# Window attention and a mixture of experts in one pipeline: the turned gates and six routing steps take an earlier place

## The diff under test

On VectorE, routing steps 12 to 14 are issued ahead of the score bias, so that six steps (9 to 14) stand there, and five (15 to 19) behind the token variance; and gate product 5 is issued ahead of the maxima of the next strip's first pair. On TensorE the gates' turn stands directly behind the residual's turn, ahead of the second turn of probabilities (or of the turn of x planes that stands there in slots that take). On ScalarE the copy of the turned gates stands ahead of the keys' second half. No operation is added, removed or resized.

```diff
--- before.py
+++ after.py
@@ -536,12 +536,11 @@
                     turn_probs(j, 0, work)
                 if mixing:
                     residual(j - 3, 1 - p)
+                    turn_gates(j - 3)
                 if work.take:
                     take(work.batch, *work.take, 0, j)
                 elif attending:
                     turn_probs(j, 1, work)
-                if mixing:
-                    turn_gates(j - 3)
                 if routing_on:
                     turn_tokens(j - 2)
                 if mixing:
@@ -707,12 +706,12 @@
                     copy_k(j + 1, 1 - p, 0)
                 if attending:
                     copy_probs(j, 0)
+                if mixing:
+                    copy_turned_gates(j - 3)
                 if projecting:
                     copy_k(j + 1, 1 - p, 1)
                 if work.take:
                     take(work.batch, *work.take, 0, B_T[:, :])
-                if mixing:
-                    copy_turned_gates(j - 3)
                 if routing_on:
                     copy_tokens(j - 2)
                 if projecting:
@@ -980,13 +979,13 @@
             def slot(j, p, work, on):
                 projecting, attending, outputting, routing_on, mixing = stages(on)
                 if mixing:
-                    routing(j - 3, 9, 11)
+                    routing(j - 3, 9, 14)
                 if attending:
                     bias(j, 1)
                 if routing_on:
                     token_variance(j - 2)
                 if mixing:
-                    routing(j - 3, 12, 19)
+                    routing(j - 3, 15, 19)
                 if outputting:
                     reciprocals(j - 1)
                 if attending:
@@ -1011,10 +1010,10 @@
                     bias(j + 1, 0)
                 if outputting:
                     normalise(j - 1)
+                if mixing:
+                    gate(j - 3, 1 - p, 5)
                 if projecting:
                     maxima(j + 1, 0)
-                if mixing:
-                    gate(j - 3, 1 - p, 5)
                 if outputting:
                     add_input(j - 1, 1 - p)
                 if mixing:
```

## What the kernel has to compute

```python
x = x + conv_ref(ln_c(x), Wq, bq, Wkv, bkv, rel_bias, Wproj, bproj)
# conv_ref: softmax attention in windows of 8x8 positions, 4 heads of 16, with a relative bias
#   attn = softmax((q * dh**-0.5) @ k.T + bias);  out = (attn @ v) @ Wproj + bproj
t = to_tokens(x)                       # 64 channels a token
t = t + ffn_ref(ln_t(t), router_w, router_b, expert_w, expert_b)
# ffn_ref: router_probs = softmax(t @ router_w + router_b) over 8 experts; the top 2, renormalised,
#   weigh the two experts' outputs t @ expert_w[e] + expert_b[e]
x = from_tokens(t, x)
```

## Baseline

| | before |
|---|---|
| median of 3 runs | 1396.92 us (1395.99 to 1397.34) |
| profiled execution | 1397.41 us |
| span of its trace | 1395.6 us |
| TensorE matmul busy | 1208.6 us (87%) |
| VectorE busy | 1161.0 us (83%) |
| ScalarE busy | 877.3 us (63%) |
| GpSimd busy | 880.6 us (63%) |
| mean granted TensorE clock | 0.986 of full speed |
| chain that ended last | PE 45%, DVE 27%, issue 12%, ACT 10%, DMA 4% |

### One profiled run, no edit

One profiled execution on the slowest core, in us unless ns is written; L12 is line 12 of the kernel. 1 busy time (PEld: TensorE's weight loads), 2 busy tenths in 40 slices (PEclk: granted clock), 3 DMA queues, 4 the chain that ended last, 5 costly groups with the idle time before them and its releaser, 6 DMA issues.

```text
span 1395.6 us, 47420 instructions
## 1 busy us (share of the span) xinstructions
PE 1208.6 (87%) x19715; PEld 786.3 (56%) x19840; DVE 1161.0 (83%) x2476; ACT 877.3 (63%) x1617; POOL 880.6 (63%) x758
## 2 busy tenths in 40 slices
PE   4288999988999999988999999998899999999985
PEld 3266565555566656555555655665565555665541
DVE  7738888888888888888888888889888888888875
ACT  5356676666666667666666766765766666666642
POOL 0246776765766677685666667777666666666642
PEclk9979999999999999999999999999999999999998
DMA  6003332321222333332122323322222222222221
GB/s 176 16 11 72 86 84 67 86 64 41 57 64 67 69 86 78 73 71 60 46 56 64 85 67 85 87 64 56 57 49 64 56 65 62 50 58 57 64 63 38
DMA packets 95552, 91.52 MB, mean 66 GB/s; under 512 B 26797, under 2 KB 62253, under 8 KB 95342
## 3 DMA queue, kind: packets, MB, share of 16 engines
q1 hardware_dynamic: 95342, 88.49, 27.3%
HBM read 36.03 MB, written 17.83 MB: 39 GB/s over the span
## 4 chain that ended last, share of the span: by engine, by line
PE 45%; DVE 27%; issue 12%; ACT 10%; DMA 4%; POOL 1%; SPq 1%; DVEq 0%; POOLq 0%; ACTq 0%
PE bank_y L521 11%; DVE t_g L978 8%; PE bank_s L405 7%; PE bank_s L379 6%; DVE mx L870 5%; PE bank_o L433 5%; PE bank_p L448 4%; DVE sums L808 4%; ACT k_m L641 3%; PE bank_t L420 3%; DVE prob L863 3%; PE bank_p L510 3%; ACT g_t L689 2%; PE bank_g L510 2%; PE bank_t L389 2%
## 5 line engine op out<-in xcount | busy, mean ns | idle before, releaser
L1070 POOL TENSOR_TENSOR prob<-prob,mx 128x512 f32<-128x512 f32 x256 | 261.6, 1043 | 92.5 <-DVE mx L870 92.5
L521 PE MATMUL bank_y<-t_g,w_exp 128*64 128x512 f32 x1024 | 267.1, 616 | 18.1 <-DVE t_g L978 17.2
L1092 POOL TENSOR_TENSOR t_g<-t_t,g_copy 128x512 f32<-128x512 f32 x128 | 165.3, 1291 | 176.2 <-ACT g_copy L693 176.2
L661 ACT ACTIVATE prob<-prob 128x512 f32<-128x512 f32 x256 | 161.0, 629 | 148.1 <-POOL prob L1070 146.4
L665 ACT ACTIVATE prob_t<-bank_t 128x512 f32<-128x512 f32 x256 | 152.6, 596 | 146.3 <-PE bank_t L420 146.3
L863 DVE TENSOR_TENSOR prob<-bank_s,rel 128x1024 f32<-128x1024 f32 x128 | 156.6, 1223 | 82.1 <-PE bank_s L405 82.0
L1082 POOL TENSOR_TENSOR ln<-ln,mhalf 128x8 f32<-128x8 f32 x64 | 105.0, 1640 | 158.5 <-DVE ln L906 158.5
L420 PEld LDWEIGHTS bank_t<-idn,prob 128*128 128x128 f32 x1024 | 110.7, 144 | 146.2 <-issue 115.9
L420 PE MATMUL bank_t<-idn,prob 128*128 128x128 f32 x1024 | 168.6, 288 | 25.2 <-ACT prob_t L665 19.6
L978 DVE TENSOR_TENSOR t_g<-t_t,bank_p 128x512 f32<-128x512 f32 x256 | 173.7, 679 | 4.0 <-PE bank_p L510 3.9
L405 PEld LDWEIGHTS bank_s<-k_m,q_t 32*64 32x64 f32 x4096 | 114.6, 136 | 72.8 <-issue 69.2
(11 more groups left out here) (111 smaller groups left out, 2369.6 us busy)
## 6 DMA issues: line engine op xcount, KB each, us to landing
t_t<-t_rout SPq DMA_DIRECT2D x256, 128.0 KB, 3.7
x_in<-in_x SPq DMA_DIRECT2D x68, 256.0 KB, 3.5
r_b<-recip_rows SPq DMA_DIRECT2D x64, 256.0 KB
out_y<-y_out SPq DMA_DIRECT2D x128, 128.0 KB, 2.5
r_in<-sum_b SPq DMA_DIRECT2D x64, 16.0 KB
recip_rows<-r_out SPq DMA_DIRECT2D x64, 16.0 KB, 1.4
gate_sel<-in_sel SPq DMA_DIRECT2D x1, 512.0 KB
rel<-in_relb SPq DMA_DIRECT2D x1, 256.0 KB
```

The costliest lines, as they stand in the source:

```text
L521: mm(B_Y[C * a:C * a + C, :], w_exp[:, pair, :], t_g[:, (2 * pair + a) % TG, :], start=False, stop=(pair == MIXES // 2 - 1), skip_group_ch ...
L661: A(prob[:, i], prob[:, i], ACT.Exp).then_inc(p_ready.sem, 1)
L1070: G.tensor_tensor(sc, sc, mx[:, i, :].unsqueeze(2).broadcast_to([P, 2 * HEADS, NTOK]), ALU.subtract).then_inc(s_shifted.sem, 1)
L1092: G.tensor_tensor(t_g[:, u % TG, :], t_t[:, p, u % 2, :], g_copy[:, n % 2, :], ALU.mult).then_inc(tg_pool.sem, 1)
```

## On the chip

The kernel now needs 1.7% less time.

The changed kernel took 1374.06 us (median of 4 runs, 1371.55 to 1376.19), the kernel before 1397.13 us beside it (1395.99 to 1400.48). The ratio is 0.9832, with a 95% interval of 0.9804 to 0.9860: it is 23 us faster, 1.7%.

The account below looks back on a forecast made before the run. No engine was taken as full; a loop of waits through VectorE and TensorE set the time. Savings of 34 x 0.35 + 24 x 0.45 = 23 us gave 1374 us, range 1361 to 1391.

Parts of the forecast that it names:

- Three steps fit ahead of the bias: VectorE, ahead of the score bias: routing steps 12 to 14, about 0.8 us, just fit into its 0.85 us wait.
- The gates' turn fits in TensorE's hole: TensorE, ahead of the second turn of probabilities: routing ends early enough for turning the gates within its 0.46 us wait.
- my case for slower: Routing ends after TensorE is free, delaying its later turns: 0.25 us in each of 58 slots, 1411 us; chance 0.09.
- Plain slots: VectorE, ahead of the first gate product: 0.35 us gained in each of about 34 plain slots.
- Slots with planes: VectorE, ahead of the first gate product: 0.45 us of a 0.98 us wait gained in each of 24 slots.
- 34 other slots: The count of plain slots, about 34, each given 0.35 us for VectorE's wait ahead of the first gate product.
- my sum: Whole loop: 34 x 0.35 us plus 24 x 0.45 us, given as 23 us saved.
- Gate product 5: Issued ahead of the maxima, it takes away TensorE's 0.25 us wait ahead of the gate matmul that needs it.

## Review

### Why the prediction was right, and where its terms were off

**The outcome and its main cause.** I had predicted 1374 us, and the kernel took 1374.06 us. The main cause is that VectorE's first gate product comes sooner behind the score bias, and that TensorE is not made late by it: 6.06 us instead of 6.88 us in a slot that also takes planes of x, 6.04 us instead of 6.53 us in a plain one. Over 60 slots this stretch fell from 407.4 to 372.2 us, while the rest of the loop back to the next bias did not shrink (806.3 and 813.3 us). The chain behind it has four links: end of routing, gates' turn on TensorE, its copy on ScalarE, gate matmul. Parts of the change put back, one kernel each, show that every link is needed (medians over the 24 slots that take planes and the 24 plain ones; the ratio is to the kernel before):

| kernel | ratio | planes: first product, slot | plain: first product, slot |
|---|---|---|---|
| before | 1 | 6.88, 20.81 us | 6.53, 19.20 us |
| whole change | 0.9832 | 6.06, 20.01 us | 6.04, 18.78 us |
| ScalarE's copy put back | 0.9973 | 6.88, 20.82 us | 6.06, 19.07 us |
| gates' turn and copy put back | 1.0012 | 6.88, 20.81 us | 6.54, 19.26 us |
| routing steps 12 to 14 put back | 0.9997 | 6.21, 20.74 us | 6.20, 19.20 us |
| gate product 5 put back | 0.9839 | 6.16, 20.11 us | 6.10, 18.77 us |

With routing steps 12 to 14 put back behind the token variance the first product comes sooner all the same, and the time is that of before: there the rest of the loop grew by as much (806.3 to 834.0 us), because TensorE and ScalarE had stood for the end of routing.

**Three steps fit ahead of the bias.** I had said that steps 12 to 14 fill VectorE's 0.85 us wait for the scores. They do: in a plain slot the last of them starts at 1055.08, takes 0.23 us, and the bias starts at 1055.39 with no wait. Routing ends 3.54 us behind the bias instead of 4.37 us. Filling this wait is worth nothing by itself: with the gates' turn and copy put back, the bias still had no wait, and the time was that of before.

**The gates' turn fits in TensorE's hole.** I had said that it goes into TensorE's idle 0.46 us ahead of the second turn of probabilities. It does, and that turn still starts 4.34 us behind the bias. With the three routing steps put back it does not fit: TensorE then waited 0.52 us for the end of routing in the slot read, and the turn behind it came later. That was the mechanism of my case for slower, routing that ends after TensorE is free. At that size it cancelled the gain (1399.23 against 1400.08 us), and did not make the kernel slower.

**Plain slots: the term was a little small.** I had counted 0.35 us a slot, the idle time ahead of the first gate product in one slot's row, and no more, since the maxima ahead of it wait for the transfer of the sums. Bias to bias fell by 0.42 us in the median (19.20 to 18.78 us), and the first gate product moved up by 0.49 us. The mechanism held: the reciprocals came 4.48 us behind the bias in the median both before and after, and the changed kernel's product follows the maxima without a wait. The size was off, because in the slot read the reciprocals ran 4.75 us behind the bias (1043.43 less 1038.68) and hid part of the wait for the gate matmul: 0.35 us there, 0.62 us in the median of the plain slots. One slot's wait was read as every slot's.

**Slots with planes: the term was too small by a third.** I had counted 0.45 us of the 0.98 us, since TensorE would limit the rest. It did not: bias to bias fell by 0.80 us in the median, and the 24 slots fell by 16.5 us, 0.69 us each, against my 10.8 us. VectorE runs from the first gate product to the next bias in 13.94 us with hardly a wait, and TensorE's waits there in the slot before were waits for VectorE (0.22 us for a gate product, 0.64 us of a weight load for the normalised output, 0.25 us for gate product 5), which fits TensorE's having moved up with it.

**The count, and the luck in the sum.** I had given 0.35 us to 34 other slots, 11.9 us. There are 36, which together fell by 11.6 us: 24 plain ones by 9.4 us, 3 that only sum squares by 1.4 us, and 9 with the statistics' steps by 0.8 us, nearly nothing. So the 60 slots fell by 28.2 us in the profiled executions, against 22.7 us in my sum. That the medians differ by 23.1 us all the same is in part luck: filling and draining took 2.4 us more, and the profiled execution of the changed kernel, 1371.55 us, was the fastest of its four, 2.5 us below their median.

**Gate product 5.** I had said that gate product 5 ahead of the maxima takes away a wait of TensorE of 0.25 us, and had not put it into the sum. With that product put back behind the maxima alone the kernel took 1377.73 us (ratio 0.9839 against 0.9832). A likely reason is in the trace: in the changed kernel the experts' last matmuls wait 0.19 us for gate product 7 (1053.21), which stands behind the addition of the input, and VectorE does the same work ahead of that addition in either order.

**Which engine counted.** TensorE has the highest matmul busy share before (87% against VectorE's 83%), and giving it back its 0.25 us wait cost nothing that could be measured. But the loop runs through both: with the three routing steps put back it was TensorE's delay that took the gain away. The Trainium skill, page "Perfetto Trace Analysis", section "Identifying the Most-Contended Engine", says to work first on the engine with the highest occupancy, and to judge TensorE not by its matmul busy time but, among others, by that of its weight loads. Those are 56% here, so by that rule VectorE is the engine to look at. The runs agree in part: the time came from a wait of VectorE, but filling another wait of VectorE, the 0.85 us ahead of the bias, brought nothing by itself. The Trainium skill, same page, section "Optimization Strategy", says to find that engine's gaps, see what ends each, and make that start sooner; VectorE's wait for the gate matmul (49.9 us in all before, 15.7 us after) and the matmul's for ScalarE's copy (37.3 us before, none listed after) are such a chain, and the time came from there.

### What to carry to other kernels

In a loop of in-order engines, measure each event from one fixed event of the slot (here the bias): the stretch in which the difference lies is the one that counts, and what does not change there is not worth a term. A chain across several engines has to be moved up link by link; one link left at its place (here one copy, 1.4% of the time) can hold all of the gain in part of the slots. Then check that no engine is made late behind that event, as the stretch behind it can grow by what the first one lost. Read a wait in several slots before it becomes a term, and count the slots of each kind.

### What was not expected

- Putting a link back leaves little or nothing of the gain: with the copy, the three routing steps, or the gates' turn and the copy back, the kernel took 1395.7, 1399.23 and 1402.19 us, beside 1400.08 us before. With all links moved and only gate product 5 back it took 1377.73 us.
- A wait that was removed reappeared as a wait for the transfer of the sums (17.5 us before, 67.7 us after), with no loss of time, as the reciprocals come 4.48 us behind the bias in the median of both kernels. VectorE now has 0.95 us idle ahead of them in a plain slot, and since the first gate product follows them and the maxima without a wait, an even earlier gates' chain could hardly move it up. Whether an earlier transfer of the sums would was not tried.
- With steps 12 to 14 late and the gates' turn early, the first gate product came 0.7 us sooner in a slot with planes and the slot was still 20.7 us: the tokens' copy, 0.45 us later, had taken over. Whether a different order of ScalarE's copies would get that back was not tried.
